# Attention layers: the q projection and the output projection trade places, and one engine's small steps are merged

## What was changed

In each step, the q projection of tile t+2 moves from the end of PE's list to its middle (after k's transpose), and the output projection of tile t-1 moves from there to the end. They trade their PSUM banks (heads 0 and 4), and the waits follow. h is transposed for tile t+3 in place of t+2. The low parts of O (`o_lo`) are computed by POOL and not by DVE. `norms` handles k and q of a tile in one sequence over 16 columns, where it had two sequences over 8; k's normalization on DVE now waits for the end of the whole sequence, the instruction that makes `a_q8` included. POOL's order is rotate q, `o_lo` of group 1, rotate k, norms, `o_lo` of group 0. The lists of ACT and DVE are reordered to match.

```diff
-        out_work = score_bank(4)
-        q_work = lambda x: work if x == 0 else score_bank(0)
+        out_work = score_bank(0)
+        q_work = lambda x: work if x == 0 else score_bank(4)
...
# TensorE
                     if x == 1:
                         pe.wait_ge(a_hT_lo, START + G + 1)
-                    if x >= 2:
-                        pe.wait_ge(a_PT_lo, START + (G + x - 2) * PAIRS + 2)
+                    if x == 2:
+                        pe.wait_ge(a_hT_lo, START + G + 2)
+                    if x >= 3:
+                        pe.wait_ge(a_PT_lo, START + (G + x - 3) * PAIRS + 2)
...
-                        pe.wait_ge(a_S_masked, START + (G + x - 1) * H + 1)
+                        pe.wait_ge(a_hT_hi, START + G + x + 1)
+                        pe.wait_ge(a_hT_lo, START + G + x + 1)
+                    if x >= 2:
+                        pe.wait_ge(a_S_masked, START + (G + x - 2) * H + H // 2 + 1)
                     project(0, x, q_work(x), a_q_mm)
...
-                        if here(t - 1):
-                            project_out(t - 1)
+                        if here(t + 2):
+                            q_project(t + 2)
                         if here(t + 1):
                             q_T(t + 1)
-                        if here(t + 2) and t >= 0:
-                            h_T(t + 2)
+                        if here(t + 3):
+                            h_T(t + 3)
...
                             k_project(t + 2)
                         if here(t):
                             p_T(t, 3)
-                        if here(t + 2):
-                            q_project(t + 2)
+                        if here(t - 1):
+                            project_out(t - 1)
...
# ScalarE
-                        if here(t + 1) and t >= 0:
-                            square(0, t + 1)
-                            q_copy(t + 1)
                         if here(t - 1):
                             o_copy(t - 1, 1, 0)
                             o_copy(t - 1, 1, 1)
                         if here(t):
                             normalize(t, 1)
                             p_T(t, 0)
+                            exp(t, 4)
+                            exp(t, 5)
                         if here(t - 1):
                             o_hi(t - 1, 1)
                         if here(t):
-                            exp(t, 4)
-                            exp(t, 5)
+                            normalize(t, 2)
                         if here(t + 1):
                             value(t + 1)
                         if here(t):
                             p_T(t, 1)
+                            exp(t, 6)
+                            exp(t, 7)
                         if here(t + 1):
                             k_T(t + 1)
-                        if here(t):
-                            normalize(t, 2)
-                            exp(t, 6)
+                        if here(t + 2):
+                            square(0, t + 2)
                         if here(t + 1):
                             q_T(t + 1)
-                        if here(t + 2) and t >= 0:
-                            h_T(t + 2)
+                        if here(t + 3):
+                            h_T(t + 3)
+                        if here(t + 2):
+                            q_copy(t + 2)
...
# VectorE
                 def k_norm(x):
-                    dve.wait_ge(a_rs_step, START + (2 * (G + x) + 1) * NORM_STEPS)
+                    dve.wait_ge(a_norms_set, START + G + x + 1)
...
-                def o_lo(x, g):
-                    dve.wait_ge(a_O_hi, START + GROUPS * (G + x) + g + 1)
...
# GpSimd
-                def norms(which, x):
-
-                    base = (2 * (G + x) + 1 - which) * NORM_STEPS
-                    own = slice(which * H, which * H + H)
-                    pool.wait_ge(a_ss_set, START + 2 * (G + x + 1) - which)
-                    if which == 1:
-                        pool.wait_ge(a_k_normed, START + G + x)
-                    elif x >= 2:
+                def norms(x):
+
+                    base = (G + x) * NORM_STEPS
+                    pool.wait_ge(a_ss_set, START + 2 * (G + x + 1))
+                    pool.wait_ge(a_k_normed, START + G + x)
+                    if x >= 2:
                         pool.wait_ge(a_S_masked, START + (G + x - 1) * H)
...
-                    if which == 0:
-                        waits_end(pool)
-                        pool.tensor_scalar(a_q8[:, x % 2, :], a_rs[:, 0:H], -8.0, None, ALU.mult).then_inc(a_norms_set, 1)
+                    waits_end(pool)
+                    pool.tensor_scalar(a_q8[:, x % 2, :], a_rs[:, 0:H], -8.0, None, ALU.mult).then_inc(a_norms_set, 1)
+
+                def o_lo(x, g):
+                    pool.wait_ge(a_O_hi, START + GROUPS * (G + x) + g + 1)
+                    pool.tensor_tensor(a_OT[1][:, 2 * g:2 * g + 2, :], a_O[:, 2 * g:2 * g + 2, :], a_OT[0][:, 2 * g:2 * g + 2, :],
+                                       ALU.subtract).then_inc(a_O_lo, 1)
...
                 for t in STEPS:
-                    if here(t + 1):
-                        rotate_q(t + 1)
-                        norms(0, t + 1)
-                    if t == -1:
-                        clear_carry()
+                    if here(t + 2):
+                        rotate_q(t + 2)
+                    if here(t - 1):
+                        o_lo(t - 1, 1)
                     if here(t + 2):
                         rotate_k(t + 2)
-                        norms(1, t + 2)
+                        norms(t + 2)
+                    if here(t):
+                        o_lo(t, 0)
```

More of the change, by code:

```diff
@@ L737, in project_out @@
                     if here(x + 1):
-                        pe.wait_ge(a_S_masked, START + (G + x + 1) * H + H // 2 + 1)
+                        pe.wait_ge(a_S_masked, START + (G + x + 2) * H + (1 if here(x + 2) else 0))
                     if x == 0:
@@ L760, in scores @@
                     for i in (2 * g, 2 * g + 1):
-                        if i == 1 and x >= 2:
+                        if i == 3 and x >= 2:
                             pe.wait_ge(a_out_set, START + G + x - 1)
-                        if i == 3 and here(x + 1):
+                        if i == 1 and here(x + 1):
                             pe.wait_ge(a_q_copied, START + G + x + 2)
@@ L779, in p_T @@
                             pe.wait_ge(a_QT_lo, START + G + x + 2)
-                        if here(x + 2):
-                            pe.wait_ge(a_hT_lo, START + G + x + 3)
+                        if here(x + 3):
+                            pe.wait_ge(a_hT_lo, START + G + x + 4)
+                    if i == 0 and x == 0:
+                        pe.wait_ge(a_hT_lo, START + G + 3)
                     for odd in range(2):
@@ L1002, in square @@
                     act.wait_ge((a_q_mm, a_k_mm)[which], START + G + x + 1)
-                    act.wait_ge(a_ss_set, START + 2 * (G + x) + 1 - which)
+                    act.wait_ge(a_ss_set, START + 2 * (G + x) + (which if x else 1 - which))
                     act.activation(a_sq[:], (q_work(x), work)[which][:], ACT.Square).then_inc((a_q_squared, a_k_squared)[which], 1)
@@ L1044, in o_hi @@
                         act.wait_ge(a_O_sum[odd], START + GROUPS * (G + x) + g + 1)
+                    if x > 0:
+                        act.wait_ge(a_wo_mm, START + G + x)
                     act.activation(a_OT[0][:, 2 * g:2 * g + 2, :], a_O[:, 2 * g:2 * g + 2, :], ACT.Copy).then_inc(a_O_hi, 1)
@@ L1096, in body @@
                             p_T(t, 1)
+                            exp(t, 6)
+                            exp(t, 7)
                         if here(t + 1):
                             k_T(t + 1)
-                        if here(t):
-                            normalize(t, 2)
-                            exp(t, 6)
+                        if here(t + 2):
+                            square(0, t + 2)
                         if here(t + 1):
                             q_T(t + 1)
-                        if here(t + 2) and t >= 0:
-                            h_T(t + 2)
+                        if here(t + 3):
+                            h_T(t + 3)
+                        if here(t + 2):
+                            q_copy(t + 2)
                         if here(t):
-                            exp(t, 7)
                             o_copy(t, 0, 0)
+                            normalize(t, 3)
                             o_copy(t, 0, 1)
-                            normalize(t, 3)
                             p_T(t, 2)
-                            o_hi(t, 0)
                         if here(t + 1):
@@ L1124, in body @@
                             normalize(t + 1, 0)
+                        if here(t):
+                            o_hi(t, 0)
                 return Heads(head_h, head_k, head_q, body)
@@ L1361, in o_sum @@
                     dve.tensor_tensor(total, o_parts(odd)[HD:P, :, 0, :], total, ALU.add).then_inc(a_O_sum[odd], 1)
```

(79 more changed lines are left out.)

## The computation

```python
# B=2, N=2048, DIM=512, HEADS=8, DIM_HEAD=64, WINDOW=256, HID=1365, DEPTH=2, float32
def _layer(x, wqkv, qs, ksc, wo, lg, lb, w1, b1, w2, b2):
    b, n, _ = x.shape
    h = shift_token(x)
    qkv = h @ wqkv
    q, k, v = jnp.split(qkv, 3, axis=-1)
    to_heads = lambda t: t.reshape(b, n, HEADS, DIM_HEAD).transpose(0, 2, 1, 3)
    q, k, v = (to_heads(q), to_heads(k), to_heads(v))
    q = l2norm(q) * qs
    k = l2norm(k) * ksc
    q, k = rotary_xpos(q, k)
    o = local_attention(q, k, v)          # window of 256, masked softmax
    o = o.transpose(0, 2, 1, 3).reshape(b, n, INNER)
    x = x + o @ wo
    ...                                   # layer norm and gated feed-forward
    return x

def reference(x, cond_1024, ...):
    y = _L0_cond_ref(cond_1024[:, None, :], x, ...)   # conditioning: clipped scores times v, projected
    for l in range(2):
        y = _layer(y, ...)
    return x + y
```

## The kernel as it stood

| | before |
|---|---|
| median of 3 runs (lowest to highest) | 3279.44 us (3274.03 to 3279.64) |
| the profiled execution's own time | 3281.98 us |
| its span | 3279.8 us |
| PE busy over the span | 3108.5 us (95%) |
| VectorE (DVE) busy | 1940.3 us (59%) |
| ScalarE (ACT) busy | 1513.4 us (46%) |
| GpSimd (POOL) busy | 1123.1 us (34%) |
| granted TensorE clock, mean | 0.977 |

### One profiled run, no edit

How to read it: one execution, slowest core, us unless ns; L and a number is a source line. 1 busy time by engine, 2 the same in 40 slices (tenths; PEclk the granted TensorE clock), 3 DMA queues, 4 the chain that set the end, 5 groups by cost and what they waited for, 6 DMA issues and landing times.

```text
span 3279.8 us, 49483 instructions
## 1 busy us (share of the span) xinstructions
PE 3108.5 (95%) x16534; PEld 2570.3 (78%) x16534; DVE 1940.3 (59%) x4061; ACT 1513.4 (46%) x3198; POOL 1123.1 (34%) x2438
## 2 busy tenths in 40 slices
PE   9997999999986999999998999999995999999999
PEld 8986888878765888888877788888874888887887
DVE  4655888888875333333323888888885443333332
ACT  1116888888872111111113888888883111111111
POOL 0316666666647000000035666666664200000000
PEclk8998999999987999999999999999996999999999
DMA  4420121111114111001131111111104211111110
GB/s 148 141 75 27 65 65 56 65 65 63 52 55 116 39 39 39 15 25 39 39 118 37 56 65 65 56 65 65 51 32 119 64 39 52 45 52 52 52 39 20
DMA packets 149789, 194.58 MB, mean 59 GB/s; under 512 B 23286, under 2 KB 90998, under 8 KB 149284
## 3 DMA queue, kind: packets, MB, share of 16 engines
q1 hardware_dynamic: 133700, 175.69, 16.5%
q10 hardware_dynamic: 15840, 15.73, 1.5%
HBM read 120.06 MB, written 41.95 MB: 49 GB/s over the span
## 4 chain that ended last, share of the span: by engine, by line
PE 73%; POOL 14%; issue 7%; DVE 3%; ACT 3%; POOLq 0%; DVEq 0%; SPq 0%; ACTq 0%
PE bank L343 21%; PE bank L345 20%; PE bank L344 20%; PE bank L578 3%; PE bank L805 3%; PE bank L769 3%; POOL a_krot L1632 2%; POOL a_tmp L1628 2%; POOL a_krot L1630 2%; PE bank L784 2%; POOL a_rt L1604 1%; POOL a_rs L1607 1%; POOL a_rt L1603 1%; DVE a_krot L1304 1%; POOL a_rt L1606 1%
## 5 line engine op out<-in xcount | busy, mean ns | idle before, releaser
L1161 ACT ACTIVATE f_gate<-bank,f_b 128x512 f32<-128x512 f32 (+1 forms) x176 | 121.4, 690 | 998.8 <-PE bank L345 998.8
L1510 DVE SCALAR_TENSOR_TENSOR f_uraw<-bank,f_b,f_gate 128x512 f32<-128x512 f32 (+1 forms) x176 | 132.1, 750 | 756.3 <-ACT f_gate L1161 756.2
L343 PE MATMUL bank<-f_hT_hi,f_w_hi 128*128 128x512 f32 (+1 forms) x1408 | 556.7, 395 | 15.6 <-ACT f_hT_hi L1142 14.2
L345 PE MATMUL bank<-f_hT_hi,f_w_lo 128*128 128x512 f32 (+1 forms) x1408 | 553.1, 393 | 0.0
L344 PE MATMUL bank<-f_hT_lo,f_w_hi 128*128 128x512 f32 (+1 forms) x1408 | 552.5, 392 | 0.0
L343 PEld LDWEIGHTS bank<-f_hT_hi,f_w_hi 128*128 128x128 f32 (+1 forms) x1408 | 261.0, 185 | 77.7 <-ACT f_hT_hi L1142 15.0
L1339 DVE CUSTOM_DVE_ANT_0 a_S<-bank,a_masks,a_q 128x384 f32<-128x384 f32 x512 | 302.4, 610 | 32.8 <-POOL a_q L1610 19.3
L1057 ACT ACTIVATE a_P<-a_S,a_bias 128x384 f32<-128x384 f32 x512 | 310.5, 612 | 11.9 <-DVE a_bias L1339 11.8
L345 PEld LDWEIGHTS bank<-f_hT_hi,f_w_lo 128*128 128x128 f32 (+1 forms) x1408 | 260.9, 185 | 64.4
L344 PEld LDWEIGHTS bank<-f_hT_lo,f_w_hi 128*128 128x128 f32 (+1 forms) x1408 | 261.1, 185 | 62.6
L1050 ACT ACTIVATE a_P<-a_P,a_inv 128x384 f32<-128x384 f32 x512 | 287.5, 611 | 46.0 <-DVE a_inv L1345 42.8
(11 more groups left out here) (165 smaller groups left out, 6799.7 us busy)
## 6 DMA issues: line engine op xcount, KB each, us to landing
a_h<-x_layer_in SPq DMA_DIRECT2D x128, 128.0 KB, 2.2
a_res<-x_layer_in SPq DMA_DIRECT2D x64, 256.0 KB, 3.5
x_after_attention<-out_tiles SPq DMA_DIRECT2D x64, 256.0 KB, 2.7
f_res<-x_after_attention SPq DMA_DIRECT2D x64, 256.0 KB, 3.2
f_stage<-in_L_ffn_w SPq DMA_DIRECT2D x60, 256.0 KB, 3.5
a_V<-a_V SPq DMA_DIRECT2D x28, 512.0 KB, 5.1
f_h<-x_after_attention ACTq DMA_DIRECT2D x28, 512.0 KB, 4.2
c_x<-in_x SPq DMA_DIRECT2D x32, 256.0 KB, 3.1
```

What stands on the lines that cost most here:

```text
L343: pe.matmul(dst, w[0], m[0], start=start, stop=False)
L345: return pe.matmul(dst, w[1], m[0], start=False, stop=stop)
L1510: dve.scalar_tensor_tensor(f_uraw[0:ROWS[m], m % 2, :], bank[pair_of(u, m, end)][0:ROWS[m], :], f_b1[0:ROWS[m], 0, m:m + 1], f_gate[0:ROWS ...
```

## Expected

The prediction took k's chain of waits, closing once per attention tile, as the bound: net about 0.3 us a tile (21.65 us), 0.3 x 62 = 19 us or so, less 1 for filling, giving 3261 us, 3242 to 3281 in 8 cases of 10.

## Measured

The kernel now needs 1.1% less time.

| | before | after |
|---|---|---|
| median | 3277.78 us (3274.03 to 3279.64, 4 runs) | 3241.27 us (3239.23 to 3243.91, 4 runs) |
| ratio | | 0.9889 (95% interval 0.9874 to 0.9904) |
| span of the profiled execution | 3279.8 us | 3241.7 us |
| one tile of attention, layer 1 / layer 2 | 21.98 / 21.98 us | 21.48 / 21.52 us |

A forecast was written before the change was run, and what follows sets the result against it.

The forecast's parts named there:

- the wait of TensorE that goes: Attention tile: PE's wait before the output projection for DVE's subtraction leaves the loop, about 0.8 us a tile.
- the ends of the attention stages: Filling the pipeline costs 1 us, as k's first transpose now waits for q's rotation as well.
- The loop, and what closes it: Attention: a chain of waits through k's normalization, transpose, projection, square, copy, rotation and norms closes once per tile, every 21.97 us.
- What is added: k's normalization also waits for a_q8, 0.20 us gap and 0.24 us; twice the columns in 14 steps, 0.05 to 0.1.
- The 1.5 us that leave DVE were off the loop: Attention: the 1.5 us of work leaving DVE were off the loop that sets the tile.
- the sign of the gain: Whole kernel: faster with chance 0.74, within 0.2% 0.14, slower 0.12.
- The floor: Attention: PE idles only 1.0 us a tile, so about 21.0 us is the floor and 64 us the most to win.
- The way to a slower kernel: ACT late for k's projection: k's copy slips 0.6 us a tile, loop grows 0.3 net, about 3298 us; slower 0.12.

## Afterwards

### Why the prediction was wrong

The change made the kernel faster, as forecast, but by 36.5 us where 18 were predicted (3261 us); the measured 3241.3 us lies just below the range of 3242 to 3281. Two terms of its sum were mis-sized above all: the wait of TensorE that goes, put at 0.8 us a tile where 1.03 us went (13 us in all), and the ends of the attention stages, put at 1 us of loss where they gave 8.5 us.

**The main cause.** The new order of the work made the kernel faster: it takes a wait of 1.03 us a tile off TensorE. With the order alone, norms in two sequences and the subtractions for O's low parts on DVE, the kernel took 3216.8 us against 3279.0 before, ratio 0.9807 (0.9790 to 0.9823); the whole change has 0.9889 (0.9874 to 0.9904). Of the two other parts one helps and one hurts. With the subtractions moved to POOL as well the kernel took 3209.1 us. With the norms of k and q merged on top of that, which is the whole change, it took 3241.3: the merging cost 32 us, 27 of them because k's normalization then waits for the instruction that makes a_q8 (3214.3 us without that wait).

**The loop, and what closes it: right.** The prediction had one chain per tile: k's normalization, k's transpose, TensorE's work up to k's projection, then square, copy, rotation and norms of k. The chain is the same after the change, and its length is that of the tile, 21.48 us. Its two parts, up to k's square and from there to the next normalization, moved by -1.03 and +0.54 us. When k's normalization no longer waited for the instruction that makes a_q8, the tile fell to 21.10 us and the kernel to 3214.3 us.

**The wait that goes: right in kind, too small in size.** The prediction took 0.8 us off the loop for the wait ahead of the output projection; 1.03 us went. The 0.80 us was read as idle time of the matmul side; the weight-load side had 1.01 us in the same place. From start to start, k's transpose to the next projection's first matmul took 1.46 us before (701.25 to 702.71) and takes 0.41 now (710.18 to 710.59), a difference of 1.05. The duration of 0.66 us that the profile gives the four transposes runs past the 0.41 us after which the next matmul starts, and hid 0.25 us of the wait. The Trainium skill, Perfetto Trace Analysis, section Tensor Engine Instruction (MATMUL, LD_WEIGHTS), says that their end times are estimated from the size of the instruction and not observed; the trace agrees, by the 0.66 against 0.41 us. Over 58 even intervals the missed 0.23 us is 13 us, the largest miss of the sum.

**What is added: right in kind, the width too small.** The prediction added 0.44 us for a_q8 and 0.05 to 0.1 for the wider steps, 0.49 to 0.54 together. The norms grew by 0.63 us (4.38 to 5.01). With k's normalization no longer waiting for a_q8 the norms took 4.59 us, so the width costs 0.21 us and a_q8 the rest, 0.42: steps of 128x8 took 0.20 us, steps of 128x16 with two inputs 0.22 to 0.23. That the second part of the loop still grew only by 0.54 us is luck: the way from k's square to the norms became 0.09 us shorter (5.25 to 5.16), which the prediction did not have.

**"The 1.5 us that leave DVE were off the loop": wrong.** Two subtractions left DVE, of 1.50 and 0.92 us a tile. With both back in gaps of DVE, and nothing else of the change undone, the tile grew from 21.48 to 21.83 us and the kernel to 3261.2 us. What counts is not DVE's busy time but POOL's delay: a subtraction on DVE with both inputs in SBUF, beside a norms step, stretched that step from 0.20 to 0.44 us, and k's loop waits for that step. A collision of the same kind made TensorE's wait in the first place: in the kernel before the subtraction took 0.41 us where POOL did nothing (at 957.34) and 1.50 us beside q's rotation on POOL (at 701.11), and TensorE waited for it:

```profile
700.50 0.69 DVE L1304 TENSOR_TENSOR a_krot<-a_krot,a_rs 128x512 f32<-128x512 f32 x1 [0.54 <-POOL a_rs L1607]
...
700.54 1.78 POOL L1617 TENSOR_TENSOR a_tmp<-a_qraw,a_rope 128x512 f32<-128x512 f32 x1
701.11 1.50 DVE L1365 TENSOR_TENSOR a_OT_lo<-a_O,a_OT_hi 128x256 fp32r<-128x256 f32 x1
...
957.34 0.41 DVE L1365 TENSOR_TENSOR a_OT_lo<-a_O,a_OT_hi 128x256 fp32r<-128x256 f32 x1
```

The Trainium skill, SBUF — State Buffer, section Who interferes with whom, says that a DVE instruction with two SBUF inputs contends with a GpSimd instruction that reads SBUF, and that the one that issues first keeps the port while the other is blocked. The trace agrees, with three instructions in a row: k's normalization on DVE began at 700.50; POOL's multiplication, begun 0.04 us later, took 1.78 us where its like for k took 1.29 to 1.30, and ended at 702.32; DVE's subtraction, begun at 701.11, ended at 702.61. It is k's normalization that stretches the multiplication and not the subtraction: with the subtraction moved elsewhere the multiplication still took 1.80 us.

**A second constraint, not seen.** The prediction put the gain down to one wait. In the kernel before q's rotation, which runs on POOL behind k's norms, ended at 705.12 us, 0.4 us ahead of q's transpose at 705.51; 0.5 us of the rotation's length is the meeting with k's normalization just told (1.78 against 1.29). With the first wait alone taken away from the kernel before, by an earlier place for DVE's subtraction, TensorE waited for that rotation, and the tile fell only from 21.98 to 21.80 us and the kernel to 3269.5 us; 0.28 us of the tile went to a norms step that the moved subtraction held up. The new order gets the whole 1.03 us because q is projected half a tile earlier and POOL rotates it ahead of k's rotation and norms (715.75 to 719.65 us in the changed kernel), so that it is ready long before its transpose. This is read from the traces; no run lifts these two constraints and nothing else. That the prediction had the sign of the gain right is thus in part luck: it counted one constraint, and the change lifts both.

**The floor: right.** About 21.0 us a tile was given as TensorE's own. With norms in two sequences and the subtractions on POOL the tile is 20.90 us, and TensorE is busy 399.07 us of 400. The 64 us given as the most that can be won hold for the tiles alone (63.5 us over the even intervals): that kernel is 71 us faster than the kernel before (3280.4 to 3209.1 us), with the rest at the ends of the stages.

**The ends of the stages: wrong in sign.** The prediction took 1 us from the gain for filling the pipeline. The ends gave 8.5 us instead (2.6 in the first tiles, 5.9 in draining). The drain, from the last k normalization to the last output of attention, takes 91.5 us over both layers before, 85.6 with the whole change and 83.8 with the new order alone, but 90.5 with only TensorE's wait taken from the kernel before. So the shorter drain comes with the new order; which of its moves does it stays open.

**The way to a slower kernel did not come.** It was feared that ACT would be late for k's square, as q's square and copy now stand ahead of it. ACT waited 0.77 us for TensorE there (at 720.74 us), so it was early.

By terms: 0.50 us a tile, the mean over the 58 even intervals, in place of 0.3 makes 29 us in place of 19, and 8.5 us from the ends in place of -1.

### What to carry to other kernels

When one wait is about to be taken out of a loop, look at what the next instructions of that engine need and when it was ready: here a second input arrived 0.4 us ahead of its use, and removing the visible wait of 1.03 us alone gave 0.18 us a tile. Look, too, at what the moved instruction will now run beside. Merging two chains of small instructions saves the engine's time, but where only one of the two results is urgent, it puts the other's work ahead of it; keep them apart, or let the consumer wait for the step that it needs. Time TensorE from start to start, and compare the idle time of its weight loads with that of its matmuls.

### What the hardware showed that was not expected

A step of POOL's chain of dependent instructions costs about the same for 8 as for 16 columns, 0.20 against 0.22 us, so at these widths it is the count of steps that matters. A DVE subtraction of 0.40 us delayed such a step of POOL by 0.13 to 0.28 us (0.33, 0.44 and 0.48 us in place of 0.20, in three kernels). k's normalization on DVE, 0.69 us long, delays POOL more: the timeline of the changed kernel has POOL's own subtraction at 1.24 us beside it (at 709.47 us, 0.04 us after the normalization began) and, beside DVE instructions that take one input from PSUM, at

```profile
719.62 0.73 POOL L1615 TENSOR_TENSOR a_OT_lo<-a_O,a_OT_hi 128x256 fp32r<-128x256 f32 x1
```

0.73 us. The price of a neighbour can thus be as large as the work itself, and the better engine for a small subtraction is the one whose delay nobody waits for.
